# Query and key stacks in an attention pipeline: interleaved rows, one write and four reads, and other steps for projection, values and down projection

### Which function is being tuned?

```python
# B = 8 sequences, S = 256, D = 192, H = 12, DH = 16, float32
xn = layernorm(x, g1, b1)
q, k, v = (einsum('bshd,hed->bshe', heads(xn), w) + b for each of q, k, v)
p = softmax(q @ k.T / sqrt(DH))
x = x + concat_heads(p @ v)
x = x + gelu(layernorm(x, g2, b2) @ w1.T + b1) @ w2.T + b2
```

### What does the change do?

The low and high parts are stored interleaved, three rows for each feature, in the order in which the stacks want them: the second copy of the high part is written by four multiplications by one on GpSimd (`doubled`). One DMA writes all three rows, and two reads for the queries and two for the keys, of 48 rows each, replace twelve reads of 16 rows. The low parts become four VectorE instructions (two of 64 partitions) in place of three. In addition, pieces of the steps change place: on TensorE the transposes of the next input go ahead of four MLP chunks, all three projections into step 1, the values from step 3 to step 5, and the whole second half of the down projection into step 3; on ScalarE and VectorE the matching pieces follow. The transposes of the MLP input go to another PSUM bank.

```diff
-SPLIT_ROWS = ((0, 0, 1), (0, 1, 0))
+LOWS, DUPS = 4, 4
+Q_LOW, K_LOW = 2, 1
+SPLITS = ((0, 0, P, Q_LOW), (1, 0, D2, Q_LOW), (1, D2, P, K_LOW), (2, 0, P, K_LOW))
-        cq = sb("cq", [P, 2, TILES_QK, S], F32R)
+        cq = sb("cq", [P, TILES_QK, 3, S], F32R)
+        one = sb("one", [P, 1])
...
-                sp.wait_ge(hi_ready, (u + 1) * TILES_QK)
-                flat = scratch.rearrange("a (m p) s -> a p m s", p=P)
-                sp.dma_start(flat[0], cq[:, 0, :, :].bitcast(F32)).then_inc(parts_out, 16)
-                sp.wait_ge(lo_ready, (u + 1) * TILES_QK)
-                sp.dma_start(flat[1], cq[:, 1, :, :].bitcast(F32)).then_inc(parts_out, 16)
-                sp.wait_ge(parts_out, 32 * (u + 1))
+                sp.wait_ge(lo_ready, (u + 1) * LOWS)
+                sp.wait_ge(dup_ready, (u + 1) * DUPS)
+                sp.dma_start(scratch.rearrange("(m p r) s -> p m (r s)", p=P, r=3),
+                             cq[:, :, :, :].rearrange("p m r s -> p m (r s)").bitcast(F32)).then_inc(parts_out, 16)
+                sp.wait_ge(parts_out, 16 * (u + 1))
                 for i, dst in enumerate((qs, ks)):
-                    src = scratch[:, i * D:(i + 1) * D, :].rearrange("a (p h d) s -> a h d p s", h=2, d=DH)
+                    src = scratch[i * 3 * D:(i + 1) * 3 * D, :].rearrange("(p h r) s -> h r p s", h=2, r=MROW)
                     for a in range(2):
-                        for r, part in enumerate(SPLIT_ROWS[i]):
-                            row = SLOT * a + DH * r
-                            to = dst[row:row + DH, bass.ds(u % COPIES, 1), :, :].rearrange("p a j s -> p (a j) s")
-                            sp.dma_start(to.bitcast(F32), src[part, a]).then_inc(stacked, 16)
+                        to = dst[SLOT * a:SLOT * a + MROW, bass.ds(u % COPIES, 1), :, :]
+                        sp.dma_start(to.rearrange("p a j s -> p (a j) s").bitcast(F32), src[a]).then_inc(stacked, 16)
...
+            def doubled(u):
+
+                for n, (m, r0, r1_, low) in enumerate(SPLITS):
+                    pool.wait_ge(hi_ready, u * TILES_QK + m + 1)
+                    wait_from(pool, dup_ready, u * DUPS + n)
+                    high = cq[r0:r1_, m, 0, :].bitcast(F32)
+                    nc.gpsimd.tensor_tensor(cq[r0:r1_, m, 3 - low, :].bitcast(F32), high,
+                                            one[r0:r1_, :].to_broadcast([r1_ - r0, S]), ALU.mult).then_inc(dup_ready, 1)
+                pool.wait_ge(dup_ready, (u + 1) * DUPS)
...
                 if vit and back2:
                     add(i - 2, att, att_ready, att_added, 0)
+                if loop or i + 1 < N:
+                    doubled(i + 1)
                 if mlp and back2:
                     norm(1, pool2_step, i - 2, tok)
...
@@ TensorE, body
                         if back2:
                             weighted(i - 2, c2, 2)
-                        if vit and back3:
-                            mlp_up(i - 3, range(2, FC))
                         if nxt:
                             input_t(i + 1)
-                        if tok and back3:
-                            mlp_up(i - 3, range(0, FC))
+                        if mlp and back3:
+                            mlp_up(i - 3, range(2 if vit else 0, FC))
                     if s == 1:
+                        if nxt:
+                            project(i + 1, (0, 1))
                         if back2:
                             output_t(i - 2)
                         if nxt:
-                            project(i + 1, (0, 1))
+                            project(i + 1, (2,))
                         if vit and back1:
                             scores_t(i - 1, c1, s)
                     if s == 2:
-                        if nxt:
-                            project(i + 1, (2,))
...
                     if s == 3:
-                        if nxt:
-                            values(i + 1)
...
-                            mlp_down(i - 3, 1, range(0, FC // 2))
+                            mlp_down(i - 3, 1)
                     if s == 4:
+                        if back1:
+                            weighted(i - 1, c1, 1)
                         if vit and back2:
                             mlp_input_t(i - 2)
-                        if mlp and back3:
-                            mlp_down(i - 3, 1, range(FC // 2, FC))
-                        if back1:
-                            weighted(i - 1, c1, 1)
-                    if s == 5 and vit and back2:
-                        mlp_up(i - 2, range(0, 2))
+                    if s == 5:
+                        if nxt:
+                            values(i + 1)
+                        if vit and back2:
+                            mlp_up(i - 2, range(0, 2))
...
@@ ScalarE, body
                         if back2:
                             out_t(i - 2, 2)
-                        if vit and back3:
-                            hidden(i - 3, range(2, FC))
                         if nxt:
                             input_scaled(i + 1)
...
-                        if not tok and back1:
+                        if mlp and back3:
+                            hidden(i - 3, range(2 if vit else 0, FC))
+                        if nxt:
+                            high_parts(i + 1, (0, 1))
+                        if vit and back1:
                             exps(i - 1, 0)
                     if s == 1:
                         if nxt:
-                            high_parts(i + 1, (0, 1))
+                            high_parts(i + 1, (2,))
                         if back1:
                             exps(i - 1, 1)
...
@@ VectorE
-                for m in tiles:
-                    v.scalar_tensor_tensor(out=cq[:, 1, m, :], in0=ps[:, 2, (m % 2) * S:(m % 2 + 1) * S],
-                                           scalar=bias_of(u, m), in1=cq[:, 0, m, :],
-                                           op0=ALU.add, op1=ALU.subtract).then_inc(lo_ready, 1)
+                for m, r0, r1_, low in SPLITS:
+                    if m in tiles:
+                        v.scalar_tensor_tensor(out=cq[r0:r1_, m, low, :],
+                                               in0=ps[r0:r1_, 2, (m % 2) * S:(m % 2 + 1) * S],
+                                               scalar=bias_of(u, m, r0, r1_), in1=cq[r0:r1_, m, 0, :],
+                                               op0=ALU.add, op1=ALU.subtract).then_inc(lo_ready, 1)
...
+                    if s == 1 and nxt:
+                        low_parts(i + 1, (0, 1))
                     if s == 1 and back2:
                         output(i - 2)
                     if s == 1 and nxt:
-                        low_parts(i + 1, (0, 1))
-                    if s == 2 and nxt:
                         low_parts(i + 1, (2,))
```

More of the change, by code:

```diff
@@ L204, in attention_stage @@
         proj_done, hi_ready, lo_ready = sem("proj_done"), sem("hi_ready"), sem("lo_ready")
+        dup_ready, one_ready = sem("dup_ready"), sem("one_ready")
         parts_out, stacked = sem("parts_out"), sem("stacked")
@@ L216, in attention_stage, with bias_of @@
         half3, eps = cst["newton"][:, 0, :], cst["newton"][:, 1, :]
-        def bias_of(u, m):
-            return cb[:, m, bass.ds(u // B, 1)] if vit else cb[:, m, 0:1]
+        def bias_of(u, m, r0=0, r1_=P):
+            return cb[r0:r1_, m, bass.ds(u // B, 1)] if vit else cb[r0:r1_, m, 0:1]
         def at_unit(t_, u):
@@ L239, in attention_stage @@
         NC = 16 * 4 * CH
-        REP = 16 * 12
+        REP = 16 * 4
         def loads_of(u, n):
@@ L379, in body @@
                     add(i - 3, yb, y_read, x_ready, B)
+            nc.gpsimd.memset(one[:, :], 1.0).then_inc(one_ready, 1)
+            pool.wait_ge(one_ready, 1)
             if vit:
@@ L385, in _ @@
                 norm(0, pool_step, 0, False)
+            doubled(0)
+            if not tok:
                 norm(0, pool_step, 1, False)
@@ L403, in input_t @@
                 pe.wait_ge(xhat_ready, u + 1)
-                wait_from(pe, lo_ready, u * TILES_QK)
+                wait_from(pe, lo_ready, u * LOWS)
                 wait_from(pe, mt_ready, 2 * u - 2)
@@ L413, in project @@
                 else:
-                    pe.wait_ge(lo_ready, u * TILES_QK + 2)
+                    pe.wait_ge(lo_ready, u * LOWS + 3)
                 for m in tiles:
@@ L427, in values @@
                 wait_from(pe, v_ready, u)
-                wait_from(pe, oT_ready, (u - 2) * GROUPS + 1)
+                wait_from(pe, oT_ready, (u - 2) * GROUPS + 2)
                 for t in range(T):
@@ L455, in max_t @@
                 if hf == 0:
-                    pe.wait_ge(lo_ready, upto(u + 2) * TILES_QK)
+                    pe.wait_ge(lo_ready, upto(u + 2) * LOWS)
                 else:
@@ L479, in weighted @@
                     wait_from(pe, att_ready, u)
-                if g == 1:
+                if g > 0:
+                    pe.wait_ge(oT_ready, u * GROUPS + g)
+                if g == 2:
```

(41 more changed lines are left out.)

### What did one profiled run look like?

How to read it: one execution, slowest core, us unless ns; L and a number is a source line. 1 busy time by engine, 2 the same in 40 slices (tenths; PEclk the granted TensorE clock), 3 DMA queues, 4 the chain that set the end, 5 groups by cost and what they waited for, 6 DMA issues and landing times. The chain is left out here.

```text
span 3506.2 us, 59216 instructions
## 1 busy us (share of the span) xinstructions
PE 2645.7 (75%) x17304; PEld 1973.1 (56%) x17304; DVE 1541.6 (44%) x4205; ACT 1465.7 (42%) x2997; POOL 525.2 (15%) x2089
## 2 busy tenths in 40 slices
PE   2677457888788888888888888888565873666998
PEld 1455335555565655555555555556334872445998
DVE  2354534454445445455444554444223544444221
ACT  0333125455545555455555555555231321333433
POOL 1021212221222222222122221222100000000000
PEclk8788759899989889899998998989785895777999
DMA  4331033333343333343233333332010422331000
GB/s 86 70 61 25 23 69 70 75 78 71 59 86 69 72 77 61 72 86 71 66 79 66 69 86 70 69 68 48 12 37 3 177 96 57 70 70 69 0 0 18
DMA packets 254757, 219.99 MB, mean 63 GB/s; under 512 B 73648, under 2 KB 246704, under 8 KB 254640
## 3 DMA queue, kind: packets, MB, share of 16 engines
q1 hardware_dynamic: 248880, 217.07, 27.5%
q0 software_dynamic: 768, 1.57, 0.4%
q10 hardware_dynamic: 4992, 0.02, 0.1%
HBM read 150.53 MB, written 68.03 MB: 62 GB/s over the span
## 5 line engine op out<-in xcount | busy, mean ns | idle before, releaser
L827 DVE TENSOR_REDUCE vit_mx<-vit_ps 128x4 f32<-128x1024 f32 x384 | 469.4, 1222 | 765.5 <-PE vit_ps L448 765.2
L656 ACT ACTIVATE vit_pt<-vit_ps 128x512 f32<-128x512 f32 x768 | 416.5, 597 | 196.2 <-PE vit_ps L469 194.7
L539 PE MATMUL vit_ps<-vit_xn,vit_w 128*128 128x256 f32 x1536 | 432.3, 430 | 34.0 <-DVE vit_yb L901 33.9
L469 PE MATMUL vit_ps<-vit_qs,vit_ks 64*128 64x256 f32 x1536 | 246.2, 320 | 233.3 <-DMA vit_qs<-negated_maxima 154.9
L539 PEld LDWEIGHTS vit_ps<-vit_xn,vit_w 128*128 128x128 f32 x1536 | 308.5, 215 | 164.8 <-DVE vit_yb L901 58.4
L469 PEld LDWEIGHTS vit_ps<-vit_qs,vit_ks 64*128 64x128 f32 x1536 | 162.3, 198 | 310.3 <-issue 157.4
L549 PE MATMUL vit_ps<-vit_w,vit_hid 128*128 128x192 f32 x1536 | 304.3, 344 | 0.6 <-ACT vit_hid L684 0.6
L489 PE MATMUL vit_ps<-vit_pt,vit_va 128*32 128x256 f32 x3072 | 268.1, 478 | 18.5 <-ACT vit_xn L675 18.5
L549 PEld LDWEIGHTS vit_ps<-vit_w,vit_hid 128*128 128x128 f32 x1536 | 262.0, 201 | 33.0 <-issue 31.9
L448 PE MATMUL vit_ps<-vit_ks,vit_qs 48*128 48x256 f32 x1536 | 207.8, 333 | 67.7 <-DMA vit_ks<-query_key_parts 65.3
L684 ACT ACTIVATE vit_hid<-vit_ps,vit_b 128x256 f32<-128x256 f32 x384 | 174.9, 472 | 169.6 <-PE vit_ps L539 168.8
(11 more groups left out here) (366 smaller groups left out, 4693.6 us busy)
## 6 DMA issues: line engine op xcount, KB each, us to landing
query_key_parts<-vit_cq SPq DMA_DIRECT2D x128, 384.0 KB, 2.8
vit_qs<-query_key_parts SPq DMA_DIRECT2D x384, 96.0 KB, 3.0
vit_ks<-query_key_parts SPq DMA_DIRECT2D x384, 96.0 KB, 4.0
moe_w<-in_moe_w_dram SPq DMA_DIRECT2D x16, 768.0 KB, 4.5
moe_w<-in_moe_w_dram SPq DMA_DIRECT2D x16, 576.0 KB, 5.0
query_key_parts<-tok_cq SPq DMA_DIRECT2D x16, 384.0 KB, 3.0
vit_w<-in_vit_w_dram SPq DMA_DIRECT2D x8, 768.0 KB, 4.1
query_key_parts<-l_cq SPq DMA_DIRECT2D x16, 384.0 KB, 2.8
```

What stands on the lines that cost most here:

```text
L469: last = mm(ps[:, 3 + a, t * S:(t + 1) * S], ks[r:r + SLOT, c, k_slot(p), t * P:(t + 1) * P], qs[r:r + SLOT, c, p, :], start=True, stop=True)
L539: last = mm(ps[:, 5 + 2 * ((m + 1) % 2), 0:S], w1[:, c, m * P:(m + 1) * P], xn2[:, c, :], start=(c == 0), stop=(c == 1))
L656: go(pt[:, hd, :, :].rearrange("p t s -> p (t s)"), ps[:, 3 + a, :], ACT.Exp, scale=SCALE).then_inc(p_ready, 1)
L827: v.tensor_reduce(mx[:, p // HALF, p % HALF, :], ps[:, 0:2, :].rearrange("p a (t s) -> p (a t) s", t=T), AX.X, ALU.max).then_inc(mx_done, 1)
```

### How fast was the old version?

| what | before |
|---|---|
| median of 3 runs | 3523.18 us |
| the profiled execution's own time | 3508.23 us |
| its span in the profile | 3506.2 us |
| TensorE (PE) busy | 2645.7 us (75%) |
| VectorE (DVE) busy | 1541.6 us (44%) |
| ScalarE (ACT) busy | 1465.7 us (42%) |
| GpSimd (POOL) busy | 525.2 us (15%) |
| granted TensorE clock, mean | 0.857 of full speed |

### What was expected?

It took the DMA-queue loop in the 64 vit units as the bound: 2 + 1 - 1.7 = 1.3 us a unit, 83 us in all, shaded to 42 us, giving 3565 us; range 3420 to 3700 us.

### Faster or slower?

New time over old: 1.0395, so slower.

| | before | changed |
|---|---|---|
| median | 3521.84 us (4 runs, 3520.18 to 3524.2) | 3660.63 us (4 runs, 3655.93 to 3667.89) |
| ratio to before | 1 | 1.0395, 95% interval 1.0377 to 1.0414 |
| span in the profile | 3506.2 us | 3666.1 us |
| vit stage, first to last scores matmul | 463.9 to 2432.5 us: 1968.6 us | 472.5 to 2595.2 us: 2122.7 us |
| l1 stage, the same | 224.5 us | 214.8 us |

The kernel is slower by 139 us. The spans differ by 160 us, because the profiled execution of the kernel before, 3508.23 us, was some 12 us shorter than the shortest of the four runs, and that of the changed kernel was the longest of its four. The vit stage alone grew by 154 us; the l1 stage is 10 us shorter.

The account below looks back on a forecast made before the run.

Parts of the forecast that it names:

- A loop through the DMA queue sets the pace of a vit unit: In each of 64 vit units, about 31 us each, TensorE waits 2.5 us for maxima read behind the stacks.
- The write starts 2 us later: In a vit unit, the sole write, behind GpSimd's doublings, starts 2 us later than the first write before the change.
- a projection 0.5 us sooner: In a vit unit, the projection on TensorE comes about 0.5 us sooner, set against the later write.
- the slip of the attention output: In a vit unit, the attention output comes later, behind three low parts of some 0.45 us each.
- Four doublings take 2.7 us: On GpSimd in a vit unit, four doublings of 256 elements, behind the attention output's addition, take about 2.7 us.
- The larger write costs about 1 us: On the DMA queue, writing 1.18 MB for 0.79 adds 1.5 us, about 1 us with longer contiguous pieces.
- Four reads save 1.7 us: In a vit unit, 48-row reads take 1.7 us off the 9.9 us from first read to reading the maxima.
- From 83 us down to 42, for stalls of TensorE that the new order removes elsewhere: Over the whole kernel, the summed loss of 83 us is shaded to 42 us for TensorE stalls removed elsewhere.
- Moved TensorE work counts only if it brings the parts out sooner: In vit units, TensorE work moved between steps counts only if parts come sooner or the way behind them shortens.

### Why was the prediction right in direction and wrong in size?

The main cause of the 139 us is the place of the four doublings on GpSimd: they stand behind the addition of the attention output, and in the changed kernel that output comes 3.4 us later in a vit unit. The one write, which needs all doublings, goes out 17.4 us after TensorE passes its wait for the maxima; before, the first write went out after 14.5. With the doublings ahead of the addition, and nothing else altered, the changed kernel took 3389.85 us: 271 us less, and 0.9642 of the time before.

The prediction forecast a loss of 42 us. Its steps:

- *A loop through the DMA queue sets the pace of a vit unit* (parts written, stacks read, maxima written and read, TensorE going on). Right: in the changed kernel TensorE waited for the maxima in 53 of 54 units, and where the write went out 3.7 us earlier, with the doublings ahead, a unit was 3.65 us shorter.
- *The write starts 2 us later.* This is the step that failed. Its mechanism was right (doublings behind the addition, the attention output behind three low parts), but the term was mis-sized: it is 2.96 us in the median of the units between 900 and 1500 us, 2.53 in the mean of 62 of the 64 vit units. That 2 us came as near as this is luck, for the terms named do not add up to it. Before, the addition ended 11.33 us into the unit; an output 1.4 us later, a projection 0.5 us sooner and doublings of 2.7 us put the write at 14.9, only 0.4 us behind the first write of before. What was wrong is the slip of the attention output: 0.9 us net by these terms, 3.4 us in the traces, and with 3.4 the same sum gives the measured 17.4. The prediction let the output slip by the low parts' own time. But these wait in turn for the projection and for ScalarE's high parts: they end 12.46 us into the unit, and VectorE begins the output at 12.49, where it began at 9.12 before. The transposes that feed it also moved behind the projection, but were over at 10.48. Nor did the projection come 0.5 us sooner: it started at 8.70 us where it had started at 8.60, behind 45 matmuls instead of 51, but at a lower granted clock (0.68 instead of 0.79 in the median).
- *Four doublings take 2.7 us.* Right: 0.67 us each, back to back. The Trainium skill, GPSIMD Engine Reference, section 3.1 (Elementwise), gives 4497 ns for a two-input addition of 2048 elements; an estimate of 0.56 us for 256 follows from it, somewhat under the 0.61 to 0.67 us that the multiplications took here.
- *The larger write costs about 1 us.* It cost 0.80 us.
- *Four reads save 1.7 us.* They saved 1.07 us, and cutting them into twelve again cost 76 us over the changed kernel.
- *From 83 us down to 42, for stalls of TensorE that the new order removes elsewhere.* This was a wrong step in the sum itself: 1.3 us a unit gave 83 us, and half of it was taken off, with no row for it, although the prediction had just said that only the loop counts. Nothing was there to take off: each of the 64 units grew by 2.4 us in the mean, the stage by 154.
- *Moved TensorE work counts only if it brings the parts out sooner.* Right as a rule, but the prediction gave it 0.5 us. The new order alone, with the old layout, took 3322.92 us, 196 us less than before: its first write goes out 3.4 us earlier. The layout alone took 3597.95 us, 79 us more. Added, the two would be 116 us faster; together they are 139 us slower. The 255 us between are the collision of the two on GpSimd, and turning the two pieces round gives back 271. Even then the kernel is 67 us slower than with the order alone: the layout loses with and without the collision.

Taken as means and times 64, three terms fell short by similar amounts: the write's start by 34 us (2.53 a unit for 2), the reads by 49 us (0.94 saved for 1.7), and the 41 us taken off. Less 10 us that the larger write did not cost, they lead from the 42 us forecast to the stage's growth.

The part of the order's gain that the clock brings was not separated by a run. With the order alone a unit was 2.67 us shorter from TensorE's wait for the maxima to the first write (mean of 62 units), and 1.69 us of this lay ahead of the projection, where some 45 matmuls instead of 51 ran at a mean granted clock of 0.87 instead of 0.76. In 35 of the 62 units TensorE had the full clock there, after waits of 0 to 1.55 us; in the other 27, after waits of 1.51 to 3.02 us, it had 0.50 to 0.78. In the changed kernel 3 of 62 units had the full clock, in the kernel before 1.

### What carries over to other kernels?

Before new work goes to an idle engine, look at what stands in front of it in that engine's program order, and at what that in turn waits for: GpSimd was busy for a fifth of the span, and still cost 271 us by its order. Where an estimate lets one piece slip behind others, count from when those others end, with their own waits, not by their busy time alone. When a change has two halves, time each alone: here one half gained 196 us and hid behind a collision with the other. In a loop through a DMA queue, add up the stretches from one turn to the next, and let nothing outside the loop be counted for or against it.

### What was not expected of the hardware?

A shorter wait paid twice. In the kernel with the new order alone, after TensorE had idled 2.59 us, the next 16 matmuls of the weighted values took 1.94 us and the stretch to the projection had a mean granted clock of 0.66, a mix of the levels 1.2 and 2.4 GHz; after 0.45 us they took 1.07 us, at 1.00 (2.4 GHz). The 46 matmuls of the stretch differ by 2.8 us, on the loop. With the doublings put ahead of the addition, a unit was 4.2 us shorter from this wait to the write (mean of 62 units), and 1.6 us of it lay in these matmuls, which are the same in both kernels: 36 of 62 units had 1.00 there, 3 in the changed kernel. So it seems that a unit whose parts come early keeps its clock and brings the next parts out early too; no run held the clock or the wait fixed to show it. The Trainium skill, TensorE: Matmul & The Clock Gate, section HAM oscillation, tells of such a kernel, throttled again at each wait for a DMA; the traces here agree for most units, not for all. The length of the wait alone does not tell the level: one unit of the changed kernel kept 1.00 after 2.39 us, and one of the kernel before fell to 0.80 after 1.40 us.

Twelve reads of 16 rows and four of 48 rows move the same bytes in pieces of the same length; the twelve take about 1 us longer by the time the next transfer of the queue has landed (9.68 against 8.71 us). What of this is the issue of eight more transfers and what their service was not tried.
